# Probability transposes in row tiles behind the score products, and one gating product moved up

### What is the reference?

```python
def layer(x, ctx):
    # attention: q = layernorm(x), k = v = ctx; 16 heads of 16, 4 groups
    scores = einsum('bghsd,bgtd->bghst', q, k) * scale
    probs = softmax(scores)
    x = x + (einsum('bghst,bgtd->bghsd', probs, v) @ Wc.T + bc)
    # experts, on h = layernorm(x)
    w = top 8 of softmax(h @ gate_w.T), normalised, summed by group
    gate, up = split(einsum('th,goh->tgo', h, gate_up[dominant]))
    y = einsum('tgi,ghi->tgh', silu(gate) * up, down[dominant])
    return x + einsum('tg,tgh->th', w, y)
```

### What was edited?

The two B banks become one tensor of two banks. The first four transposes of a pair become eight: each piece of 128 columns is transposed as two row tiles of 64 rows, the upper into bank 0 and the lower into bank 1, 64 columns each. They come after the score products of the step, no longer ahead of them; all their waits stand ahead of the score products, with a new one on x1_ready, since bank 1 is also the target of the output product of the pair before. ScalarE copies both banks in one instruction. The first half of the inner transposes waits for that copy in place of x1_ready. On VectorE the gating product of up piece 2 moves ahead of the product ON. Cut to its core (lines that only rename B[1] to B[:, 1, :] are left out):

```diff
-        B = [bank("B0"), bank("B1")]
+        B = stack.enter_context(nc.psum_tensor("B", [P, 2, 512], F32))
...
-            def probs_t(p, b):
-                pe.wait_ge(probs, 2 * p + b + 1)
-                if b == 1:
-                    pe.wait_ge(pt_ready, 2 * p + 1)
-                elif not isinstance(p, int) or p >= 4:
+            def wait_first_probs(p):
+                pe.wait_ge(probs, 2 * p + 1)
+                if not isinstance(p, int) or p > 0:
+                    pe.wait_ge(x1_ready, p)
+                if not isinstance(p, int) or p >= 4:
                     pe.wait_ge(a_lo, 2 * p - 6)
                 elif p > 0:
                     pe.wait_ge(pt_ready, 2 * p)
+                elif p == 0:
+                    pe.wait_ge(prep_lo, NGU)
+
+            def first_probs_t(p):
+
                 for g in range(NG):
-                    m = pe.transpose(B[0][:, g * P:(g + 1) * P], PR[:, b, g * P:(g + 1) * P], ident[:, :])
+                    for i in range(2):
+                        rows = slice(64 * i, 64 * i + 64)
+                        m = pe.transpose(B[:, i, g * S:(g + 1) * S], PR[rows, 0, g * P:(g + 1) * P], ident[rows, rows])
+                m.then_inc(p_t, 1)
+
+            def second_probs_t(p):
+                pe.wait_ge(probs, 2 * p + 2)
+                pe.wait_ge(pt_ready, 2 * p + 1)
+                for g in range(NG):
+                    m = pe.transpose(B[:, 0, g * P:(g + 1) * P], PR[:, 1, g * P:(g + 1) * P], ident[:, :])
                 m.then_inc(p_t, 1)
...
             def step(ld, ln, nxt, s, v, m, u, d, prep):
                 if v is not None:
-                    probs_t(v, 0)
+                    wait_first_probs(v)
                 if s is not None:
...
                     score_tiles(s)
+                if v is not None:
+                    first_probs_t(v)
                 prepare(prep[0])
                 if u is not None:
                     up_piece(u, 0)
                 if d is not None:
-                    if m is not None:
+                    if v is not None:
+                        pe.wait_ge(pt_ready, 2 * v + 1)
+                    elif m is not None:
                         pe.wait_ge(x1_ready, m + 1)
                     inner_t(d, 0)
                 if v is not None:
-                    probs_t(v, 1)
+                    second_probs_t(v)
...
             def p_evac(p, b):
                 act.wait_ge(p_t, 2 * p + b + 1)
-                act.activation(PT[:, b, :, :, :, :].rearrange("p gg hp b t -> p (gg hp b t)"), B[0][:, :],
-                               ACT.Copy).then_inc(pt_ready, 1)
+                if b == 0:
+                    act.activation(PT[:, b, :, :, :, :].rearrange("p gg hp b t -> p b (gg hp) t"),
+                                   B[:, :, 0:D].rearrange("p b (g t) -> p b g t", t=S), ACT.Copy).then_inc(pt_ready, 1)
+                else:
+                    act.activation(PT[:, b, :, :, :, :].rearrange("p gg hp b t -> p (gg hp b t)"), B[:, 0, :],
+                                   ACT.Copy).then_inc(pt_ready, 1)
...
                 if d is not None:
                     inner_lo(d, 1)
+                if u is not None:
+                    gated(u, 2)
                 if v is not None:
                     dve.wait_ge(pv_done, v + 1)
...
                 if u is not None:
-                    gated(u, 2)
                     gated(u, 3)
```

More of the change, by code:

```diff
@@ L236, in xattn_moe_kernel @@
         NGU = 3 + PIECES * KC
-        PREP_BANKS = [U[0], U[1], B[1]]
+        PREP_BANKS = [U[0], U[1], B[:, 1, :]]
         def unit_bank(n):
@@ L396, in inner_t @@
                     cc = n * (FC // 2) + c
-                    m = pe.transpose(B[1 - n][:, c * P:(c + 1) * P], AW[:, cc * P:(cc + 1) * P], ident[:, :])
+                    m = pe.transpose(B[:, 1 - n, c * P:(c + 1) * P], AW[:, cc * P:(cc + 1) * P], ident[:, :])
                 m.then_inc(a_t, 1)
@@ L501, in step @@
                         pe.wait_ge(a_lo, 2 * d + 2)
-                    acc = B[1][:, 0:D]
+                    acc = B[:, 1, 0:D]
                     for h2 in range(2):
@@ L555, in inner_hi @@
                 w = FC // 2
-                act.activation(AT_hi[:, n * w:(n + 1) * w, :].rearrange("p c t -> p (c t)"), B[1 - n][:, 0:w * P],
+                act.activation(AT_hi[:, n * w:(n + 1) * w, :].rearrange("p c t -> p (c t)"), B[:, 1 - n, 0:w * P],
                                ACT.Copy).then_inc(a_hi, 1)
@@ L667, in inner_lo @@
                 dve.wait_ge(a_hi, 2 * q + n + 1)
-                dve.tensor_tensor(AT_lo[:, n * w:(n + 1) * w, :].rearrange("p c t -> p (c t)"), B[1 - n][:, 0:w * P],
+                dve.tensor_tensor(AT_lo[:, n * w:(n + 1) * w, :].rearrange("p c t -> p (c t)"), B[:, 1 - n, 0:w * P],
                                   AT_hi[:, n * w:(n + 1) * w, :].rearrange("p c t -> p (c t)").bitcast(F32),
@@ L774, in step @@
                     dve.wait_ge(xb_ready, v + 1)
-                    dve.tensor_tensor(pair(X, v), pair(X, v), B[1][:, 0:D], ALU.add).then_inc(x1_ready, 1)
+                    dve.tensor_tensor(pair(X, v), pair(X, v), B[:, 1, 0:D], ALU.add).then_inc(x1_ready, 1)
                 prepare(prep[2])
```

### What does the profiler show before the change?

How to read it: one execution, slowest core, us unless ns; L and a number is a source line. 1 busy time by engine, 2 the same in 40 slices (tenths; PEclk the granted TensorE clock), 3 DMA queues, 4 the chain that set the end, 5 groups by cost and what they waited for, 6 DMA issues and landing times.

```text
span 406.4 us, 12550 instructions
## 1 busy us (share of the span) xinstructions
PE 381.2 (94%) x3730; PEld 337.5 (83%) x3730; DVE 345.3 (85%) x1138; ACT 219.6 (54%) x658; POOL 227.7 (56%) x339
## 2 busy tenths in 40 slices
PE   2777799999999999999999999999999999999995
PEld 1655698888988888888888888889888898889984
DVE  2888799999999999999999999999999999887651
ACT  2554566555556666555555665555565665555440
POOL 2512356666655556666555566666555566555542
PEclk9997999999999999999999999999999999999998
DMA  7621101111111111111111111111111110001000
GB/s 191 160 52 28 23 9 36 32 34 36 36 34 21 23 36 34 32 34 36 36 29 20 28 36 32 33 35 36 36 23 19 36 21 20 19 19 19 15 13 28
DMA packets 54869, 14.59 MB, mean 36 GB/s; under 512 B 44962, under 2 KB 54850, under 8 KB 54850
## 3 DMA queue, kind: packets, MB, share of 16 engines
q1 hardware_dynamic: 52130, 13.65, 15.2%
q10 hardware_dynamic: 2720, 0.71, 0.8%
HBM read 10.14 MB, written 4.19 MB: 35 GB/s over the span
## 4 chain that ended last, share of the span: by engine, by line
PE 80%; DVE 8%; issue 4%; POOL 2%; SPq 2%; DMA 1%; ACT 1%; DVEq 1%; POOLq 0%
PE U L388 11%; PE U L389 10%; PE U L390 10%; PE B L504 7%; PE B L365 6%; PE A L406 5%; PE A L405 5%; PE A L404 5%; PE B L397 5%; PE A L353 4%; PE A L374 4%; PE U L494 3%; PE A L336 2%; PE A L477 1%; DVE mx L633 1%
## 5 line engine op out<-in xcount | busy, mean ns | idle before, releaser
L388 PE MATMUL U<-WU_hi,X_hi 128*128 128x384 f32 (+1 forms) x256 | 96.4, 377 | 1.0 <-DVE X_lo L770 0.9
L389 PE MATMUL U<-WU_lo,X_hi 128*128 128x384 f32 (+1 forms) x256 | 87.4, 341 | 0.0
L390 PE MATMUL U<-WU_hi,X_lo 128*128 128x384 f32 (+1 forms) x256 | 87.4, 341 | 0.0
L829 POOL TENSOR_TENSOR GW<-GT,WG 128x384 f32<-128x384 f32 x64 | 53.0, 828 | 48.6 <-DVE WG L761 48.6
L550 ACT ACTIVATE GT<-U 128x192 f32<-128x192 f32 x128 | 43.0, 336 | 65.1 <-PE U L390 65.1
L795 POOL TENSOR_TENSOR rs<-ag,half 128x1 f32<-128x1 f32 x64 | 35.3, 551 | 72.0 <-DVE ag L618 72.0
L833 POOL TENSOR_TENSOR AW<-AU,GW 128x384 f32<-128x384 f32 x64 | 64.3, 1004 | 6.2
L543 ACT ACTIVATE PT<-B 128x512 f32<-128x512 f32 x64 | 38.8, 607 | 31.5 <-PE B L365 31.5
L404 PE MATMUL A<-DN_hi,AT_hi 128*128 128x256 f32 x192 | 54.4, 284 | 0.0
L406 PE MATMUL A<-DN_hi,AT_lo 128*128 128x256 f32 x192 | 54.3, 283 | 0.0
L405 PE MATMUL A<-DN_lo,AT_hi 128*128 128x256 f32 x192 | 54.3, 283 | 0.0
(11 more groups left out here) (81 smaller groups left out, 850.9 us busy)
## 6 DMA issues: line engine op xcount, KB each, us to landing
out<-X SPq DMA_DIRECT2D x32, 128.0 KB, 1.7
X<-in_x SPq DMA_DIRECT2D x28, 128.0 KB, 2.0
VB<-in_ctx SPq DMA_DIRECT2D x128, 16.0 KB, 2.1
GU_raw<-in_L_ffn_gate_up_proj SPq DMA_DIRECT2D x8, 192.0 KB, 4.4
CTX<-in_ctx SPq DMA_DIRECT2D x28, 32.0 KB, 1.8
DN_raw<-in_L_ffn_down_proj SPq DMA_DIRECT2D x8, 96.0 KB, 2.6
X<-in_x ACTq DMA_DIRECT2D x1, 256.0 KB, 2.8
WC_raw<-in_L_xattn_Wc ACTq DMA_DIRECT2D x4, 64.0 KB, 4.2
```

The source lines that it names most:

```text
L388: pe.matmul(o, X2_hi[:, k, :], WU_hi[:, k, cols], start=(k == 0), stop=False)
L389: pe.matmul(o, X2_hi[:, k, :], WU_lo[:, k, cols], start=False, stop=False)
L390: m = pe.matmul(o, X2_lo[:, k, :], WU_hi[:, k, cols], start=False, stop=(k == KC - 1))
L829: pool.tensor_tensor(GW[:, cols].rearrange("p (g i) -> p g i", i=I), GT[:, cols].rearrange("p (g i) -> p g i", i=I), WG[:, n * h:(n + 1) * ...
```

### How long did it take before?

| what | value |
|---|---|
| time, median of 3 runs | 408.89 us (408.14 to 409.65) |
| profiled execution, own time | 408.2 us |
| its span in the trace | 406.4 us |
| PE (TensorE) busy | 381.2 us, 94% |
| PEld (weight loads) busy | 337.5 us, 83% |
| DVE (VectorE) busy | 345.3 us, 85% |
| ACT (ScalarE) busy | 219.6 us, 54% |
| POOL (GpSimd) busy | 227.7 us, 56% |
| chain that ended last | PE 80%, DVE 8%, issue 4%, POOL 2% |
| mean granted TensorE clock | 0.987 of full speed |

### What was predicted before the run?

TensorE was taken to bound the steady steps, gapless at the turn. A new wait costing 0.67 us in 29 steps gave 19 us, the moved product nothing: 427 us, range 417 to 437.

### What happened to the run time?

The edit cost 6.3% of the run time.

| | before | after |
|---|---|---|
| time, median | 409.27 us (408.14 to 409.66, 4 runs) | 434.34 us (432.42 to 437.8, 4 runs) |
| ratio, 95% interval | | 1.0627 (1.0556 to 1.0698) |
| profiled execution, its span | 408.2 us, 406.4 us | 434.24 us, 432.4 us |
| PE busy | 381.2 us, 94% | 379.5 us, 88% |
| DVE busy | 345.3 us, 85% | 347.9 us, 80% |

The account below looks back on a forecast made before the run.

Parts of the forecast that it names:

- a wait for VectorE's add at the head of the step: New x1_ready wait ahead of the score products: up piece 0 starts 0.67 us later, in 29 steps 19 us slower.
- The bound: Turn between steady steps: TensorE bounds the kernel and runs there without a gap.
- nothing later in the step gives any of it back: Rest of the step after the turn: the 0.67 us lost is not recovered, as TensorE has no gap there.
- The hand-over: From the end of VectorE's add (212.04) to the first score product (near 212.16): estimated at 0.12 us.
- the sum: Loss over the run: 29 x 0.67 = 19 us slower; 14 us if tiles halve the transposes, up to 28 us.
- It is worth nothing either way: Gating product moved ahead of ON on VectorE: 0.31 us of work pulled forward, no gain or loss.
- TensorE has no gap to fill: Later in the step, after the turn: TensorE has no idle time that could give back the 0.67 us.
- The transposes: Eight half transposes after the scores: 0.36 us if streaming like the second four; halved side by side, loss 0.49 us.
- The way to the other side: At the turn: tiled transposes vanish behind scores, saving 0.53 plus some 0.2 us against 0.85 us stall; about 410 us; faster 0.03.

### Why was the prediction right, and where it was not?

**The main cause** of the loss is the one that was forecast: a wait for VectorE's add at the head of the step. The second row tile needs the bank that the output product of the pair before has just filled, so TensorE may not begin the step's score products until VectorE has added that bank to X. Put alone into the kernel before, that wait took it from 408.07 to 437.92 us. With the rest of the change left as it was, the time followed the place of the wait: 434.34 us with four other waits behind it, 425.92 us as the last wait ahead of the score products, 411.93 us ahead of the last score product. With no such wait, since the transposes used one bank, it was 400.63 us. So the second bank with its wait cost some 34 us, and the 25 us that were measured are what is left after a gain of 8 us from the product that was moved on VectorE.

**The bound.** The prediction said that TensorE sets the pace with no gap at the turn, so that a wait there is paid in full. It was: 1.1 us of idle time in each of 23 looped steps, 25.4 us in all. A looped step took 12.42 us with the wait and 11.15 us in the same kernel without the second bank, 29 us over the loop. That nothing later in the step gives any of it back held only because the change also moved the product: with the wait alone in the kernel before, the turn grew by 1.02 us and the looped step by 0.92, as 0.1 us of an older wait at the end of the step fell away.

**The hand-over was mis-sized.** The prediction put 0.12 us between the end of the add and the first score product, an estimate that no row of the kernel before showed. In the unrolled steps it nearly holds (0.10 us). In the looped ones it was 0.52 and 0.57 us by turns, since four more waits stood behind this one, and each of them has a register instruction, for a value that hangs on the loop's counter, that runs only after the late wait. With the wait put last these instructions ran ahead of it, the hand-over was 0.14 us in the loop as well and the time 8 us lower. This 0.4 us, in 23 steps, is about 10 us that the sum lacked. A smaller part is that the score products themselves took 0.76 us in every second looped step, where 0.63 was put; why is open.

**"It is worth nothing either way" failed.** So the prediction judged the gating product of up piece 2, moved earlier on VectorE. It had looked only at what the move delays. But the transposes of the second norm write the bank which that product reads, and TensorE stood for it at the end of every step: the last down product to those transposes was 0.30 us, and after the change 0.12 us. The move alone took the kernel from 408.07 to 400.35 us. The trace of before had it: in the list of what ended TensorE's idle time at these transposes stand 7.6 us by that product, 23 times. In the view of waits of the matmul engine alone only one 2.3 us wait appears; the others are booked on the weight load ahead of the matmul. So "TensorE has no gap to fill" was wrong at that place.

**The two misses offset each other in part.** The sum had 19 us for the wait, which cost some 34, and nothing for the product, which gained 8. About 14 us too little and 8 us of gain left out leave the measured 434.34 us 7 us above the forecast 427, inside its range of 417 to 437. That it came so near is in part luck.

**The transposes.** The prediction allowed 0.36 us for the eight if they stream like the second four, and half of that if the tiles run side by side. They took 0.40 us, and four full ones at the same place 0.41. The Trainium skill, page "TensorEngine Tiling (Array Packing)", gives row tiling by two a speed-up of up to 2 (section "Theoretical Speedup"), and warns under "Instruction Overhead" against taking the factor from a dimension that is already small. The second bears on this case: each tile streams 64 columns only. Of the first nothing shows here: eight took 0.40 us where four full ones take 0.41. The same page says under "Gotcha 1: PSUM Pressure" that different row tiles write to different PSUM banks, which would make the second bank, and so the wait, the price of the tiles; no run here put both tiles into one bank.

**The way to the other side**, tiles that vanish behind the scores and leave 410 us, did not occur: the tiles saved nothing to set against the wait.

### What carries over to other kernels?

Before a new buffer is given to an early instruction, find who read it last in the step before, and when: here the add freed the second bank at 212.04 in the trace of before, 0.73 us after TensorE had gone on with its transposes (211.31), and the eight transposes took 0.40 us in all, so no saving on them could pay for that. If a late wait can't be avoided, put as much independent work as possible ahead of it, and, in a loop, put it behind all waits that are long fulfilled (8 us here). When judging a move on an engine that isn't the bottleneck, look at who waits for it as well as at what it delays, and look for waits of TensorE on its weight loads too.

### What did the runs show of the hardware that was not expected?

In a looped step each fulfilled wait that stood behind the late one added about 0.1 us to the hand-over (0.14, 0.24 and 0.52 us with none, one and four behind it). In the trace each such wait has one register instruction of 0.03 to 0.04 us, about 0.1 us after the one ahead; these start only when the late wait is over, and run two microseconds ahead of it where it stands last. In the unrolled steps, where the values are constants and no such instruction is in the trace, the hand-over was 0.10 us both with one and with four waits behind the late one.

The Trainium skill, page "TensorEngine Tiling (Array Packing)", section "Key Properties", says that a change of tiling mode drains TensorE. The traces fit this: in the kernel before, four full transposes were followed by full products after 0.36 us, and by the score products with their 32-row tiles only after 0.53 us, in looped and unrolled steps alike. No run here separates the drain from other causes of these 0.17 us.
